# Two layers of edge messages: the 0/1 matrices made by eight scalar comparisons in place of one tensor comparison

## The diff under test

Each 3-dimensional comparison of two tensors becomes eight comparisons, one per tile, of a row tensor with one scalar per partition. In layer 0 the integer keys are first copied to a float tile `key_f`, with a semaphore between the copy and its readers; a semaphore that only counts passes is shared to make room for it.

```diff
+        key_f = two("key_f", [P, G])
...
-        passed, went_on, lanes_set = sem("passed"), sem("went_on"), sem("lanes_set")
+        passed, keys_float, lanes_set = sem("passed"), sem("keys_float"), sem("lanes_set")
+        went_on = passed
...
                     if windowed:
-                        tt(same_in[b][:, :, :], bc(k.iota_row[0:P, :], 1, G), bc(relative[:, :], 2, WINDOW),
-                           ALU.is_equal)
+                        for j in range(G):
+                            nc.vector.tensor_scalar(same_in[b][:, j, :], k.iota_row[0:P, :], relative[:, j:j + 1],
+                                                    None, ALU.is_equal)
...
-                    tt(same[b][:, :, :], keyrow[b][:, :, :], bc(keys_c, 2, P), ALU.is_equal)
+                    nc.vector.tensor_copy(key_f[b][:, :], keys_c).then_inc(keys_float, 1)
+                    dve.wait_ge(keys_float, i * 2 + (b + 1))
+                    for j in range(G):
+                        nc.vector.tensor_scalar(same[b][:, j, :], keyrow[b][:, j, :], key_f[b][:, j:j + 1], None,
+                                                ALU.is_equal)
```

## The program it belongs to

```python
w = relu(edge_feature @ W_fc1) @ W_fc2          # layer 1: silu
xs, xv = s[dst], v[dst]                          # gather
tp = concatenate([w0 * xs, w3 * dot(xv, sh1), (w1 * xs) * sh1,
                  w2 * xv, w4 * cross(xv, sh1)]) # products per edge
agg = segment_sum(tp, src, num_segments=N)       # sum over equal keys
out = agg @ W_out + skip                         # then silu and sigmoid gates
```

## The kernel as it stood

| what | value |
|---|---|
| median of 3 runs | 6676.09 us (6650.26 to 6684.68) |
| profiled execution, its own time | 6691.36 us |
| span of its trace | 6689.4 us |
| busy, whole span | PE 86%, DVE 67%, ACT 68%, POOL 69% |
| 2000 to 3000 us (layer 0): PE / DVE / ACT / POOL busy | 950.58 / 698.23 / 682.77 / 817.29 us, 474 POOL instructions |
| 5000 to 6000 us (layer 1): PE / DVE / ACT / POOL busy | 948.68 / 773.72 / 866.20 / 783.64 us, 671 POOL instructions |
| granted TensorE clock in both stretches | 1.00 |

### Its profile

How to read it: one execution, slowest core, us unless ns; L and a number is a source line. 1 busy time by engine, 2 the same in 40 slices (tenths; PEclk the granted TensorE clock), 3 DMA queues, 4 the chain that set the end, 5 groups by cost and what they waited for, 6 DMA issues and landing times. The chain is left out here.

```text
span 6689.4 us, 133572 instructions
## 1 busy us (share of the span) xinstructions
PE 5736.5 (86%) x34608; PEld 4072.4 (61%) x34608; DVE 4461.5 (67%) x7802; ACT 4522.7 (68%) x15897; POOL 4634.5 (69%) x3210
## 2 busy tenths in 40 slices
PE   4387999999999999999999435999999999999990
PEld 2166878888788777777877322555555555555550
DVE  5055767777777767667766333777777777777773
ACT  1155766676667666666666324888888888888880
POOL 0046888888888888888888602777777777777770
PEclk9998999999999999999999755999999999999995
DMA  2356777776776767677767533333333333333332
GB/s 88 113 132 137 114 111 117 116 115 113 113 114 114 112 113 112 110 110 114 116 111 112 83 125 98 85 86 86 86 86 86 87 87 86 86 86 86 87 82 107
DMA packets 663744, 690.26 MB, mean 103 GB/s; under 512 B 209814, under 2 KB 593464, under 8 KB 663692
## 3 DMA queue, kind: packets, MB, share of 16 engines
q0 software_dynamic: 307200, 288.56, 31.4%
q1 hardware_dynamic: 327132, 365.55, 19.2%
q10 hardware_dynamic: 29360, 35.59, 1.5%
HBM read 454.09 MB, written 235.29 MB: 103 GB/s over the span
## 5 line engine op out<-in xcount | busy, mean ns | idle before, releaser
L912 POOL DMA_INDIRECT acc<-e_outs,e_slot x1600 | 2763.7, 1727 | 1042.3 <-issue 693.1
L886 POOL DMA_INDIRECT e_xg<-table,e_idx x1600 | 1869.8, 1169 | 839.1 <-issue 521.2
L1050 PE MATMUL bank<-e_msg,e_same 125*128 125x480 f32 x3200 | 1458.3, 578 | 8.3 <-ACT e_msg L1188 6.3
L964 PE MATMUL bank<-fc,e_hid 64*125 64x224 f32 x6400 | 1235.1, 376 | 235.3 <-ACT e_wts L1179 125.4
L964 PEld LDWEIGHTS bank<-fc,e_hid 64*125 64x125 f32 x6400 | 808.7, 184 | 676.2 <-issue 624.4
L1188 ACT ACTIVATE e_msg<-e_q,e_vec 125x64 f32<-125x64 f32 x4800 | 1214.9, 355 | 0.6 <-DVE e_q L1375 0.6
L1179 ACT ACTIVATE e_wts<-bank 125x448 f32<-125x448 f32 (+1 forms) x1600 | 756.8, 473 | 203.6 <-PE bank L964 202.6
L1050 PEld LDWEIGHTS bank<-e_msg,e_same 125*128 125x128 f32 x3200 | 559.2, 190 | 501.2 <-issue 453.8
L1039 PE MATMUL bank<-e_mapped,e_same 125*125 125x194 f32 x3200 | 740.1, 353 | 42.1 <-ACT e_outs L1226 37.5
L1379 DVE TENSOR_TENSOR e_msg<-e_wts,e_xg 125x512 f32<-125x512 f32 x200 | 138.5, 692 | 848.8 <-ACT e_xg L1197 737.3
L1213 ACT ACTIVATE e_mapped<-bank 125x448 f32<-125x448 f32 x800 | 436.3, 545 | 373.6 <-PE bank L1027 373.5
(11 more groups left out here) (143 smaller groups left out, 9737.1 us busy)
## 6 DMA issues: line engine op xcount, KB each, us to landing
e_ef<-in_ef SPq DMA_DIRECT2D x400, 250.0 KB, 3.0
e_keyrow<-in_src_row SPq DMA_DIRECT2D x200, 488.3 KB
e_row_of<-in_dst_row SPq DMA_DIRECT2D x400, 125.0 KB
nodes_acc<-acc SPq DMA_DIRECT2D x60, 468.8 KB
acc<-e_outs,e_slot POOLq DMA_INDIRECT x1600, 4.3
e_xg<-table,e_idx POOLq DMA_INDIRECT x1600
acc<-zero SPq DMA_DIRECT2D x24, 812.5 KB
acc<-e_win_outs SPq DMA_DIRECT2D x200, 96.0 KB, 1.7
```

What stands on the lines that cost most here:

```text
L886: pool.indirect_dma_start(xg[b][:, j, :], None, k.table[layer], bass.IndirectOffsetOnAxis(ap=idx_in[b][:, j:j + 1], axis=0)).then_inc(gath ...
L912: pool.indirect_dma_start(k.acc[layer][j % ACCS], bass.IndirectOffsetOnAxis(ap=slot[b][:, j:j + 1], axis=0), outs[b][:, j, :], None, compu ...
L964: return nc.tensor.matmul(w_ps[q % 2][0:P, j * WCOLS:(j + 1) * WCOLS], hid[b][half:half + 64, cols:cols + P], fc2[half:half + 64, :], star ...
L1050: ins = nc.tensor.matmul(agg_ps[b][:, 0:MSG], same_in[b][:, j, :], msg[b][:, j, :], start=j == 0, stop=j == G - 1)
```

## A guess before measuring

It took GpSimd's indirect DMAs, stretched by VectorE's long comparisons, to bound both layers. Some 0.28 us saved per group over 400 groups gives 110 us: 6676 - 110 = 6566 us, range 6450 to 6690.

## On the chip

Run time went up by 1.0%.

| | before | after |
|---|---|---|
| median | 6680.39 us (4 runs, 6650.26 to 6694.59) | 6743.16 us (4 runs, 6738.22 to 6743.6) |
| ratio, 95% interval | | 1.0101 (1.0068 to 1.0134) |
| span of the trace | 6689.4 us | 6736.3 us |

The changed kernel is about 1% slower. The forecast was 6566 us, faster, with 6450 to 6690 as its range.

What follows compares the result with a forecast made beforehand.

Steps and rivals of the forecast that it cites:

- POOL's indirect DMAs are the pace of both layers: Both layers: GpSimd's transfers with issue gaps fill about 985 of 1000 us in layer 1, some 960 in layer 0.
- VectorE's slack: Layer 1: VectorE stands idle about 2.7 us before each group, so added VectorE time was expected to fit.
- a limit to come "soon": Both layers: TensorE, about 95% busy, becomes the limit soon once GpSimd's transfers run earlier.
- POOL then waits for a short comparison only: Either layer: GpSimd waits for one comparison of at most 274 ns; up to 0.65 us per group, 260 us over 400.
- Gathers that run earlier will meet other long DVE instructions: Later products finish late and hold the next gathers; less than half the gain counted, some 0.28 us per group.
- The added VectorE time: Eight comparisons take 2.2 us against 1.2, up to 1.0 us more per group, plus a small copy in layer 0.
- The way to slower that was named: Both layers: eight back-to-back comparisons admit GpSimd only after the last; about 7050 us; slower in any way had chance 0.15.

## Afterwards

### Why the prediction was wrong

**The main cause.** The kernel became about 1% slower (6743.16 us against 6680.39) because, in layer 1, the hold of a GpSimd gather moved from a place where it cost nothing to one where it sets the start of the next group. Held means: a gather that begins inside a VectorE product or comparison of two tensors ends about 0.8 us after that instruction does, instead of after its own 0.95 us. With the tensor comparison one gather was held about 0.9 us behind it, and the last, eighth gather of the group then ran unheld in 0.95 us. With eight short comparisons that earlier gather slips through, and the last gather begins inside the 0.95 us subtraction of the cross products, is held until the 0.41 us product after it (the group's last) has ended, and takes 1.83 to 1.96 us; so it went in 176 of 199 steps, and in none before. Its data are what the next group waits for: between 5000 and 6000 us the landing gather is named as the releaser of 44 of 81 starts, none for 37, and the copy of the weights, which had released 72 of 84, for none. From a group's start to its last product (9.48 us, 0.41 more than before), on to the end of the held gather (0.83) and on to the next start (1.92) makes a cycle of 12.23 us, over the 11.95 us at which the layer ran before. The whole layer went from 11.95 to 12.28 us per group. With the comparisons in layer 1 alone the kernel took 6726.99 us, against 6676.58 us for the kernel before beside it (ratio 1.0083). With the same eight comparisons moved between the subtraction and the product, so that no last gather was held like this, it took 6676.26 us (1.0004), at 11.96 us per group.

**"POOL's indirect DMAs are the pace of both layers": this step failed, for layer 1.** GpSimd's gathers and the 0.30 us between them did fill the time, but the layer did not become faster when they became shorter. With the comparisons between the subtraction and the product the 1600 gathers took 1808.8 us instead of 1869.8, and GpSimd then stood idle for the difference, at 11.96 us per group. So something else held the layer there. The products also ended some 0.5 us later in that run, so it is no clean test of GpSimd alone, but the waits say the same. The row of a group's start pointed elsewhere before the change: it read `[2.67 <-ACT e_wts L1179]`, ScalarE's copy of the weights as the releaser, as 72 of 84 starts did in that stretch. The prediction read the 2.67 us as VectorE's slack and passed over the releaser beside it; TensorE, which it named as a limit to come "soon", feeds those copies. That the copies are what holds layer 1 at 11.95 us is read from the waits; no run changed them. GpSimd was full all the same, so a longer hold could cost: after the change the gathers took 1931.0 us, 0.31 us per group more, which is nearly the whole loss of 0.33. Whether GpSimd sets the pace of layer 0 no run shows.

**"POOL then waits for a short comparison only": right, and worth little by itself.** A gather among the comparisons took 0.95 us, and the scatter of layer 0 that had taken 2.48 us took 1.54. Up to 0.65 us per group was to come back and 0.28 was counted. In layer 1 nothing came back, and 0.33 us was lost. In layer 0, with the change there alone, the kernel took 6653.9 us (0.9967), 22 us or 0.11 us per group. Scatters lasted 1735 ns on average after the change against 1727, so in all nothing was saved on them, and where the 22 us come from is not shown.

**"Gathers that run earlier will meet other long DVE instructions": seen, but taken for a discount.** The prediction took more than half off the gain for it; in layer 1 it turned the gain into a loss, as the gather that met the products was the last of the group.

**The added VectorE time: within the bound, free by itself, but not beside the hold.** It was put at up to 1.0 us per group, within VectorE's slack. A group's last product ended 0.41 us later (9.48 against 9.07 us after the start). Two extra comparisons that nothing reads, in the kernel before, made it end 9.43 us after the start with no last gather held, and the time stayed at 6681.0 us (1.0006). In the cycle of 12.23 us the same 0.41 us counts: without it the sum would be 11.82, an estimate from the same rows, and about what the layer took before. So the loss takes both, by this sum; no run had the hold alone.

**The way to slower that was named did not happen.** It was that GpSimd gets in only after the last of the eight comparisons, about 7050 us. GpSimd was let in among them: a gather there took 0.95 to 1.01 us.

**What stays open.** The changes in layer 1 and layer 0 alone multiply to 1.0083 x 0.9967 = 1.0050, and both together measured 1.0101 (1.0068 to 1.0134). The upper ends of the two single intervals multiply to 1.0087, so part of the gap may be scatter. In the traces both layers of the full change are a little slower than in the single ones (12.28 against 12.21 us per group, 16.92 against 16.86). Why they do not simply add was not tried. Nor was it tried why the last gather is held through two instructions, when other gathers are let in between two.

### What to carry to other kernels

Before you count the shortening of a wait as a gain, ask what the work behind it waits for: read the releaser of the next stage's start, not the share of busy time. When one engine holds another, shorter instructions can shift every later meeting, so follow the last transfer of a stage and see what it will run into. The same instructions in another order can undo the loss: here it was enough to put the short ones where the last transfer begins.

### What the runs showed of the hardware

- A GpSimd indirect DMA that begins while VectorE is in a product or comparison of two tensors can be held by it: the held gathers read here end 0.81 to 0.83 us after the end of that instruction (unheld, a gather takes 0.95 us), and the held scatters 1.41 to 1.42 us after it. The Trainium skill, "SBUF — State Buffer", section "Who interferes with whom", says that a VectorE instruction with two SBUF inputs contends with a GpSimd instruction that reads SBUF; these gathers, which read their indices (`e_idx`) from SBUF, agree: one that begins inside the 1.21 us comparison takes 1.83 us.
- A gather can be held for two instructions. Begun 0.15 and 0.28 us into a 0.95 us subtraction, it was held until the 0.41 us product behind it had ended. With scalar comparisons behind the same subtraction, one begun 0.41 us into it was let go at its end. Both the moment and the next instruction differ between the two, so the runs do not say which of them decides.
- Scalar comparisons with one tensor input let a gather through in 0.95 to 1.01 us while eight of them ran back to back.
